# Token routing in 16 bits in two halves, and another order of the first weight units, statistics, norms and scales

## The chip, the cores and the metric

The kernel runs on 1 core of one Trainium2 chip. The metric is the device time of one execution in microseconds (us), as the median of the runs shown. The engines are TensorE (PE in the profile), VectorE (DVE), ScalarE (ACT), GpSimd (POOL) and SyncE (SP), which only issues transfers here.

## What is computed

2048 tokens of width 512 pass two residual steps. Both begin with a layer norm of x.

```python
tid = clip(token_ids, 0, 24999); expert = minimum(tid // 6250, 3)
for e in range(4):          # hidden = layernorm(x); Wg = Wu = Wd = ctx, 4 x 512 x 512
    g = silu(einsum('bsd,fd->bsf', hidden, ctx[e]))
    u = einsum('bsd,fd->bsf', hidden, ctx[e])
    y = einsum('bsf,df->bsd', g * u, ctx[e])
    out = where(expert == e, y, out)
x = x + tanh(g_xattn) * out
x = x + tanh(g_ffn) * int8_linear(layernorm(x), weight, bias)
```

int8_linear rounds each row of x and of the weight to 8 bits by its own largest magnitude, multiplies the integers, scales the result back and adds the bias.

## The kernel before

**Routing.** The 2048 tokens are sorted by expert into 16 tiles of 128 places. From the counts of ids, VectorE computes each token's place (slot, L893). Its lower seven bits are the lane in a tile, the rest the tile. Two one-hot tables of these (tile_hot L902, lane_hot L907) and the token numbers are multiplied so that 16 small matmuls (L796) give the token number of each place: tile_tok, the product of tile_hot and token numbers, is made by GpSimd (L330). row_of (L920) holds these numbers, and GpSimd's indirect transfers fetch the rows by it, one tile of 128 rows each (gather, L335).

**Weight units.** Each expert's 512 x 512 matrix is turned by TensorE in two units of 8 turns of 128 x 128 (unit, L649), so there are units 0 to 7. A turned unit is split into two 16-bit parts. ACT writes the high part (unit_high, L473), VectorE the low one (unit_low, L956). Both need the expert's scale: ACT squares and sums the matrix (square, L466; squares 0 and 1 are the halves of expert 0, and 2 to 4 belong to experts 1 to 3), TensorE adds over the partitions (norm, L658 to L664), and VectorE makes a power of two of it (norm, L947 and L950). A unit's bank in PSUM comes free with its low part, so later units wait on unit_lo.

**Tiles.** For tiles 0 to 3, VectorE computes the statistics of a gathered tile (x_stats, L963 to L969). For the later ones ACT does (x_sum L480, x_square L486 and L491). GpSimd raises to the power -0.5 and normalizes (x_rstd L344, x_norm L353). TensorE turns the tile (turn_x, L669), ACT takes the high and VectorE the low 16-bit half (x_high L497, x_low L977). Beyond tile 5 the turning is done by transfers.

**Pairs.** The main loop runs over J = 19 pairs of a tile and an expert, one in each step. Pair j has its first product (12 matmuls of 512 columns, L702 to L704), silu (ACT, L515), the product with the ungated half (gated, VectorE, L1107), a turn of the result (turn_a, TensorE), its high and low halves (a_high L528, a_low L1120), and the second product (L727 to L732). This one is added to the tile by VectorE (first_residual, L1064). Step s has first product s and second product s - 1. From pair 6 on transfers turn the result. The second residual step follows some steps later: statistics, scaling, rounding, an int8 product (L774), and an indirect transfer that writes the rows out (L396, L400).

**What sets the order.** The order is written by hand. Every engine has a block of its own, executes its instructions in the order written, and waits on semaphores. The route semaphore counts VectorE's steps of the routing. Ahead of the loop stand a few calls for the first units and tiles; inside, `if s == 0` and the like place further units. ACT's first calls are:

```python
            square(0)
            square(1)
            square(2)
            for n in range(4):
                unit_high(n)
            square(3)
            x_high(0)
```

keep_warm(n) (L621) issues n matmuls of 512 columns whose result nobody reads. SyncE waits for gather 0 before it loads expert 3 (L272), and for gather 3 before the second step's weight (L274).

## Time and profile before

| what | us |
|---|---|
| median of 3 runs | 162.84 (162.77 to 163.19) |
| the profiled execution's own time | 162.82 |
| its span | 160.9 |
| PE busy | 145.5 (90%) |
| DVE busy | 121.7 (76%) |
| ACT busy | 102.4 (64%) |
| POOL busy | 112.7 (70%) |

The span is the time from the first to the last instruction of the profiled execution; its own time has 1.9 us more around it. Times in the rows count from the start of the span. Busy times of engines overlap, and a row's number in brackets is idle time of the engine ahead of the row, with the instruction that ended it.

### The profile page before, as it was taken

What the parts mean: (1) busy time and instruction counts of PE and PEld (TensorE: products, weight loads), DVE (VectorE), ACT (ScalarE), POOL (GpSimd) and SP (SyncE); (2) the same over time, 40 slices, a digit from 0 to 9 for tenths busy, and PEclk for the clock granted to TensorE, in tenths of its full rate; (3) what the DMA queues carried; (4) which work ended last, traced back from release to release, by engine and by line L of the source; (5) the groups of instructions that cost most, each with busy time, mean ns of one, the idle gap of its engine ahead of it and who ended that gap; (6) DMA issues with size and microseconds to landing.
All of it is one profiled execution on the core that took longest, in us unless ns stands there. A gap on an engine that the chain in (4) does not pass through costs nothing.

```text
span 160.9 us, 2988 instructions
## 1 busy us (share of the span) xinstructions
PE 145.5 (90%) x795; PEld 76.2 (47%) x804; DVE 121.7 (76%) x260; ACT 102.4 (64%) x205; POOL 112.7 (70%) x140
## 2 busy tenths in 40 slices
PE   6896789999997999999999999999999999999900
PEld 2484445555552555444444444444444444466400
DVE  4736789879586757798888988988768777799930
ACT  6958849598784698769778787654544545534400
POOL 6342677787839634359999999959559598888640
PEclk9999999999999999999999999999999999999995
DMA  4897649675794697446997977977754744815040
GB/s 173 312 311 197 251 93 351 174 219 145 225 367 133 187 202 267 96 82 91 123 124 139 135 107 128 143 110 135 102 79 75 109 76 58 127 10 126 2 164 32
DMA packets 32303, 24.05 MB, mean 150 GB/s; under 512 B 24736, under 2 KB 24736, under 8 KB 32288
## 3 DMA queue, kind: packets, MB, share of 16 engines
q1 hardware_dynamic: 28816, 15.47, 38.3%
q0 software_dynamic: 3328, 8.39, 27.5%
q8 instruction: 7, 0.11, 0.3%
q14 instruction: 8, 0.07, 0.1%
q10 hardware_dynamic: 144, 0.01, 0.1%
HBM read 9.71 MB, written 8.39 MB: 112 GB/s over the span
## 4 chain that ended last, share of the span: by engine, by line
PE 68%; DVE 17%; issue 4%; POOL 3%; ACT 3%; DVEq 1%; POOLq 0%; ACTq 0%
PE ps_ya L727 9%; PE ps_h L702 9%; PE ps_h L704 9%; PE ps_ya L732 9%; PE ps_h L703 9%; PE ps_ya L728 9%; PE ps_ya L774 7%; DVE wt L956 4%; PE ps_q L761 2%; PE ps_x L621 2%; POOL out_dram L400 2%; DVE ffn_max L1149 1%; DVE sil L1107 1%; ACT wt L473 1%; DVE a_t L1120 1%
## 5 line engine op out<-in xcount | busy, mean ns | idle before, releaser
L702 PE MATMUL ps_h<-wt,x_t 128*128 (+1 forms) x76 | 28.8, 379 | 0.5 <-DVE x_t L977 0.5
L703 PE MATMUL ps_h<-wt,x_t 128*128 (+1 forms) x76 | 28.8, 379 | 0.0
L704 PE MATMUL ps_h<-wt,x_t 128*128 (+1 forms) x76 | 28.8, 379 | 0.0
L727 PE MATMUL ps_ya<-wt,a_t 128*128 (+1 forms) x72 | 27.3, 379 | 1.2 <-DVE a_t L1120 1.1
L728 PE MATMUL ps_ya<-wt,a_t 128*128 (+1 forms) x72 | 27.3, 379 | 0.0
L396 POOL DMA_INDIRECT out_dram<-ctx_sb,row_of x12 | 22.0, 1830 | 2.3 <-issue 2.3
L1064 DVE SCALAR_TENSOR_TENSOR xg<-ps_ya,y_coef,xg 128x512 f32 (+1 forms) x18 | 13.5, 750 | 11.5 <-PE ps_ya L732 9.8
L335 POOL DMA_INDIRECT xg<-in_x_dram,row_of x16 | 16.1, 1004 | 6.2 <-issue 3.8
L732 PE MATMUL ps_ya<-wt,a_t 128*128 (+1 forms) x72 | 18.6, 379 | 0.0
L534 ACT ACTIVATE ctx_sb<-xg,mv 128x512 f32<-128x512 f32 x16 | 11.5, 721 | 11.1 <-DVE mv L1080 9.3
L344 POOL TENSOR_TENSOR rs<-ve,half 128x1 f32<-128x1 f32 x16 | 12.0, 751 | 9.2 <-DVE ve L967 5.0
L383 POOL TENSOR_TENSOR rs<-ve,half 128x1 f32<-128x1 f32 x16 | 9.0, 564 | 12.6 <-ACT ve L538 12.6
L353 POOL TENSOR_SCALAR xn<-xg,nm,rs 128x512 f32<-128x512 f32 x16 | 14.0, 877 | 2.0 <-POOL rs L344 0.4
L1087 DVE TENSOR_REDUCE amax<-ctx_sb 128x1 f32<-128x512 f32 x16 | 11.0, 685 | 5.6 <-ACT ctx_sb L534 5.6
L388 POOL TENSOR_TENSOR ctx_sb<-ctx_sb,xg 128x512 f32<-128x512 f32 x12 | 15.2, 1264 | 0.0
L515 ACT ACTIVATE sil<-ps_h,inv_h_bits 128x512 f32<-128x512 f32 x17 | 11.7, 687 | 4.6 <-PE ps_h L704 3.8
L774 PE MATMUL ps_ya<-ffn_t,q 128*128 128x512 bf16 x52 | 13.8, 379 | 0.5
L548 ACT ACTIVATE q<-ps_q 128x512 bf16<-128x512 int16 x15 | 8.8, 588 | 8.5 <-PE ps_q L761 8.5
L524 ACT ACTIVATE a_nat<-sil 128x512 f16<-128x512 f32 x12 | 7.6, 630 | 10.3 <-DVE sil L1107 10.3
L1107 DVE SCALAR_TENSOR_TENSOR sil<-ps_h,a_bits,sil 128x512 f32<-128x512 f32 x17 | 12.7, 749 | 0.8 <-ACT sil L515 0.8
L727 PEld LDWEIGHTS ps_ya<-wt,a_t 128*128 128x128 f16 x72 | 7.0, 98 | 10.3 <-DVE a_t L1120 2.2
L378 POOL TENSOR_SCALAR ctx_sb<-ctx_sb,rtot 128x512 f32<-128x512 f32 x15 | 10.2, 683 | 2.0 <-DVE rtot L1096 2.0
(177 smaller groups left out, 305.1 us busy)
## 6 DMA issues: line engine op xcount, KB each, us to landing
out_dram<-bias_row SPq DMA_DIRECT2D x4, 1024.0 KB, 5.8
ctx_sb<-in_ctx_dram SPq DMA_DIRECT2D x3, 1024.0 KB, 8.4
ctx_sb<-in_ctx_dram SPq DMA_DIRECT2D x2, 512.0 KB, 3.9
ffn_sb<-in_L_ffn_weight_dram SPq DMA_DIRECT2D x1, 1024.0 KB, 6.2
a_t<-a_nat SPq DMA_TRANSPOSE x24, 3.4
xg<-in_x_dram,row_of POOLq DMA_INDIRECT x16, 3.7
bias_in<-in_L_ffn_bias_dram SPq DMA_DIRECT2D x1, 256.0 KB, 6.4
out_dram<-ctx_sb,row_of POOLq DMA_INDIRECT x16, 5.5
```

The costliest lines, as they stand in the source:

```text
L335: gp.indirect_dma_start(xg[:, t, :], None, x_rows, bass.IndirectOffsetOnAxis(ap=row_of[:, t:t + 1], axis=0))\
L353: gp.tensor_scalar(xn[t % 2][:, :], xg[:, t, :], nm1[:, t:t + 1], rs1[:, t:t + 1], ALU.add, ALU.mult).then_inc(R["xn"], 1)
L388: gp.tensor_tensor(o_[i % 4], yt[i % 2], xg[:, i, :], ALU.add).then_inc(R["o"], 1)
L396: gp.indirect_dma_start(out_rows, rows, o_[i % 4], None, bounds_check=N - 1, compute_op=ALU.add).then_inc(scattered[i % 4], 16)
L702: pe.matmul(to, x_hi, hi, start=(k == 0), stop=False)
L703: pe.matmul(to, x_lo, hi, start=False, stop=False)
L704: mm = pe.matmul(to, x_hi, lo, start=False, stop=(k == K - 1))
L727: pe.matmul(ps_y, a_hi, w_at(e0, 0, k, 0, D), start=(k == 0), stop=False)
L728: pe.matmul(ps_y, a_hi, w_at(e0, 1, k, 0, D), start=False, stop=False)
L732: mm = pe.matmul(ps_y, a_t[b][:, 1, k * P:(k + 1) * P], w_at(e0, 0, k, 0, D), start=False, stop=(k == K - 1))
L774: mm = pe.matmul(to, q_[i % 2][:, c * P:(c + 1) * P], ffn_t[:, c, cols], start=(c == 0), stop=(c == K - 1))
L1107: dve.scalar_tensor_tensor(out=sil[b][:, :], in0=h, scalar=by, in1=sil[b][:, :], op0=ALU.mult, op1=ALU.mult)\
```

## The change

It does three things.

1. Routing. lane and tile_of become one tile, spot, cast in one piece to 16 bits. iota_tile, token_no, tile_hot and tile_tok are 16-bit tiles with the tile number as the outer and the token column as the inner index (iota_tile is written out for all 16 columns). VectorE compares the lanes in two halves of 8 columns, and between them makes tile_tok, which was GpSimd's. TensorE's small matmuls start behind tile_tok and wait for the second half after the eighth.
2. Another order on ACT, VectorE and TensorE, in the calls ahead of the loop and in steps 0 to 2.
3. Other counts of warm-up matmuls: 5 instead of 8 ahead of the routing's matmuls, 4 behind unit 3 where 4 stood before and 8 behind it, and 3 new ones on the other half of ps_h ahead of the first product.

VectorE ahead of the loop, from the low half of unit 0 on. w_bits is an expert's scale, gathered0 the arrival of tile 0, ps_u, ps_h and ps_ya are the banks of units 0, 1 and 2. Before:

```order
L956 SCALAR_TENSOR_TENSOR wt<-ps_u,w_bits,wt 128x1024 [waits unit_hi]
L947 TENSOR_SCALAR norm_e<-ps_q 128x1 [waits norm_pe]
L950 TENSOR_SCALAR w_bits<-norm_e 128x1 [waits normed]
L956 SCALAR_TENSOR_TENSOR wt<-ps_h,w_bits,wt 128x1024 [waits unit_hi]
L963 BN_STATS bn<-xg 128x6 [waits gathered0]
L965 BN_AGGR mv<-bn 128x2 [waits bn1_done]
L967 TENSOR_SCALAR ve<-mv 128x1 [waits mv1_done]
L969 TENSOR_SCALAR nm<-mv 128x1
L956 SCALAR_TENSOR_TENSOR wt<-ps_ya,w_bits,wt 128x1024 [waits unit_hi]
L963 BN_STATS bn<-xg 128x6 [waits gathered1]
L965 BN_AGGR mv<-bn 128x2 [waits bn1_done]
```

Now:

```order
L973 SCALAR_TENSOR_TENSOR wt<-ps_u,w_bits,wt 128x1024 [waits unit_hi]
L980 BN_STATS bn<-xg 128x6 [waits gathered0]
L982 BN_AGGR mv<-bn 128x2 [waits bn1_done]
L984 TENSOR_SCALAR ve<-mv 128x1 [waits mv1_done]
L986 TENSOR_SCALAR nm<-mv 128x1
L973 SCALAR_TENSOR_TENSOR wt<-ps_h,w_bits,wt 128x1024 [waits unit_hi]
L980 BN_STATS bn<-xg 128x6 [waits gathered1]
L982 BN_AGGR mv<-bn 128x2 [waits bn1_done]
L984 TENSOR_SCALAR ve<-mv 128x1 [waits mv1_done]
L986 TENSOR_SCALAR nm<-mv 128x1
L964 TENSOR_SCALAR norm_e<-ps_q 128x1 [waits norm_pe]
L967 TENSOR_SCALAR w_bits<-norm_e 128x1 [waits normed]
```

The statistics of tiles 0 and 1 have moved ahead of the low halves of units 1 and 2, and the norm of expert 1 (norm_pe) behind both statistics.

ScalarE ahead of the loop, from the second half of expert 0's square (ctx_in4) to the first silu. The rows that write ffn_round are squares, those that write wt are high halves. Before:

```order
L466 ACTIVATE ffn_round,sq_sum<-ctx_sb 128x1024 [waits squared,ctx_in4]
L466 ACTIVATE ffn_round,sq_sum<-ctx_sb 128x2048 [waits squared,ctx_in1]
L473 ACTIVATE wt<-ps_u,w_bits 128x1024 [waits unit_t,w_scaled]
L473 ACTIVATE wt<-ps_h,w_bits 128x1024 [waits unit_t,w_scaled]
L473 ACTIVATE wt<-ps_ya,w_bits 128x1024 [waits unit_t,w_scaled]
L473 ACTIVATE wt<-ps_u,w_bits 128x1024 [waits unit_t,w_scaled]
L466 ACTIVATE ffn_round,sq_sum<-ctx_sb 128x2048 [waits squared,ctx_in2]
L497 ACTIVATE x_t<-ps_x 128x512 [waits xT_done]
L563 ACTIVATE gates<-gates 128x2 [waits gates_in]
L473 ACTIVATE wt<-ps_ya,w_bits 128x1024 [waits unit_t,w_scaled]
L515 ACTIVATE sil<-ps_h,first_bits 128x512 [waits first_scaled,h_done]
```

Now:

```order
L460 ACTIVATE ffn_round,sq_sum<-ctx_sb 128x1024 [waits squared,ctx_in4]
L467 ACTIVATE wt<-ps_u,w_bits 128x1024 [waits unit_t,w_scaled]
L467 ACTIVATE wt<-ps_h,w_bits 128x1024 [waits unit_t,w_scaled]
L460 ACTIVATE ffn_round,sq_sum<-ctx_sb 128x2048 [waits squared,ctx_in1]
L491 ACTIVATE x_t<-ps_x 128x512 [waits xT_done]
L467 ACTIVATE wt<-ps_ya,w_bits 128x1024 [waits unit_t,w_scaled]
L467 ACTIVATE wt<-ps_u,w_bits 128x1024 [waits unit_t,w_scaled]
L460 ACTIVATE ffn_round,sq_sum<-ctx_sb 128x2048 [waits squared,ctx_in2]
L559 ACTIVATE gates<-gates 128x2 [waits gates_in]
L509 ACTIVATE sil<-ps_h,first_bits 128x512 [waits first_scaled,h_done]
```

The high halves of units 0 and 1 stand ahead of expert 1's square, tile 0's high half (x_t) ahead of units 2 and 3, and unit 4 is gone into the loop.

TensorE between unit 2 and the first product. Before:

```order
L664 MATMUL ps_q<-sq_sum,ones_f 128x1 [waits squared,normed,consts]
L621 MATMUL ps_x<-warm,minus_ones 128x512 [waits route]
L621 MATMUL ps_x<-warm,minus_ones 128x512 x3
L649 MATMUL ps_u<-ident,ctx_sb 128x128 [waits unit_lo,ctx_in1]
L649 MATMUL ps_u<-ident,ctx_sb 128x128 x7
L621 MATMUL ps_x<-warm,minus_ones 128x512 x8
L669 MATMUL ps_x<-ident,xn 128x128 [waits route,xn_done]
L669 MATMUL ps_x<-ident,xn 128x128 x3
L664 MATMUL ps_q<-sq_sum,ones_f 128x1 [waits squared,normed,consts]
L649 MATMUL ps_ya<-ident,ctx_sb 128x128 [waits unit_lo,ctx_in2]
L649 MATMUL ps_ya<-ident,ctx_sb 128x128 x7
L702 MATMUL ps_h<-wt,x_t 128x512 [waits xlo_done,unit_lo,pairs]
```

Now:

```order
L654 MATMUL ps_u<-ident,ctx_sb 128x128 [waits unit_lo,ctx_in1,route]
L654 MATMUL ps_u<-ident,ctx_sb 128x128 x7
L626 MATMUL ps_x<-warm,minus_ones 128x512 x4
L674 MATMUL ps_x<-ident,xn 128x128 [waits route,xn_done]
L674 MATMUL ps_x<-ident,xn 128x128 x3
L669 MATMUL ps_q<-sq_sum,ones_f 128x1 [waits squared,normed,consts]
L626 MATMUL ps_h<-warm,minus_ones 128x512 [waits unit_lo]
L626 MATMUL ps_h<-warm,minus_ones 128x512 x2
L707 MATMUL ps_h<-wt,x_t 128x512 [waits xlo_done,unit_lo,pairs]
```

Unit 3 is no longer behind expert 1's norm, expert 2's norm and unit 4 have moved behind the first product, and fewer warm-up matmuls stand between.

The diff:

```diff
@@ -52,20 +52,20 @@
-        lane = sb("lane", [P, C], i32)
-        lane_f = sb("lane_f", [P, C], f16)
-        tile_of = sb("tile_of", [P, C], i32)
+        spot = sb("spot", [P, 2, C], i32)
+        spot_f = sb("spot_f", [P, 2, C], f16)
         iota_lane = sb("iota_lane", [P, P, C], f16)
-        iota_tile = sb("iota_tile", [P, T], f32)
-        token_no = sb("token_no", [P, C], f32)
+        iota_tile = sb("iota_tile", [P, T, C], f16)
+        token_no = sb("token_no", [P, C], f16)
-        tile_hot = sb("tile_hot", [P, C, T], f32)
-        tile_tok = sb("tile_tok", [P, C, T], f16)
+        tile_hot = sb("tile_hot", [P, T, C], f16)
+        tile_tok = sb("tile_tok", [P, T, C], f16)
...
@@ -306,7 +306,7 @@
             gp.iota(iota_row[:, :], [[1, P]], base=0, channel_multiplier=0,
                     allow_small_or_imprecise_dtypes=True).then_inc(consts, 1)
-            gp.iota(iota_tile[:, :], [[1, T]], base=0, channel_multiplier=0,
+            gp.iota(iota_tile[:, :, :], [[1, T], [0, C]], base=0, channel_multiplier=0,
                     allow_small_or_imprecise_dtypes=True).then_inc(consts, 1)
             gp.iota(token_no[:, :], [[1, C]], base=0, channel_multiplier=C,
@@ -324,12 +324,6 @@
             gp.wait_ge(consts, IDENT)
             gp.tensor_copy(ident_bf[:, :], ident[:, :]).then_inc(consts, 1)
-
-            gp.wait_ge(consts, TOKEN_NO)
-            gp.wait_ge(route, TILE_HOT)
-            gp.tensor_tensor(tile_tok[:, :, :], tile_hot[:, :, :],
-                             token_no[:, :].unsqueeze(2).to_broadcast([P, C, T]), ALU.mult)\
-              .then_inc(tile_tokened, 1)
 
             def gather(t):
@@ -554,14 +548,15 @@
             square(0)
             square(1)
+            unit_high(0)
+            unit_high(1)
             square(2)
-            for n in range(4):
-                unit_high(n)
+            x_high(0)
+            unit_high(2)
+            unit_high(3)
             square(3)
-            x_high(0)
             act.wait_ge(gates_in, 32)
             act.activation(gates[:, 2:4], gates[:, 0:2], ACT.Tanh).then_inc(tanh_done, 1)
-            unit_high(4)
 
             for s in range(J):
@@ -571,6 +566,11 @@
                 if 0 < s < BY_DMA - 1:
                     x_high(s + 1)
+                if s == 1:
+                    square(4)
+                if s == 2:
+                    x_square(4)
+                    x_sum(5)
                 if 0 <= s - 5 < T:
                     x1_centre(s - 5)
@@ -585,19 +585,24 @@
                 if s == 0:
                     x_high(1)
+                    unit_high(4)
                     unit_high(5)
-                    square(4)
                 if s == 1:
+                    x_sum(4)
                     unit_high(6)
                 if s == 2:
                     unit_high(7)
+                if s == 2:
+                    x_sum(6)
                 for t in normed_at(s + 1):
-                    x_square(t)
+                    if t > 4:
+                        x_square(t)
                 for t in normed_at(s):
                     if t >= BY_DMA:
                         x_high(t)
                 for t in normed_at(s + 2):
-                    x_sum(t)
+                    if t > 6:
+                        x_sum(t)
                 if s == 2:
                     act.wait_ge(ffn_in, 32)
@@ -633,7 +638,7 @@
               .then_inc(counted, 1)
 
-            keep_warm(8)
+            keep_warm(5)
 
             def unit(n):
@@ -790,10 +795,11 @@
                           start=True, stop=True).then_inc(ffn_turned, 1)
 
-            pe.wait_ge(tile_tokened, 1)
-            pe.wait_ge(route, LANE_HOT)
+            pe.wait_ge(route, TILE_TOK)
             for c in range(C):
-                mm = pe.matmul(ps_x[:, 0:T], lane_hot[:, :, c], tile_tok[:, c, :], start=(c == 0),
+                if c == C // 2:
+                    pe.wait_ge(route, LANE_HOT_1)
+                mm = pe.matmul(ps_x[:, 0:T], lane_hot[:, :, c], tile_tok[:, :, c], start=(c == 0),
                                stop=(c == C - 1))
             mm.then_inc(slotted, 1)
@@ -801,14 +807,14 @@
             unit(1)
             unit(2)
+            pe.wait_ge(route, ROW_OF)
+            unit(3)
+            keep_warm(4)
+            turn_x(0)
             norm(1)
-            pe.wait_ge(route, ROW_OF)
-            keep_warm(4)
-            unit(3)
-            keep_warm(8)
-            turn_x(0)
-            norm(2)
-            unit(4)
+
+            pe.wait_ge(unit_lo, 2)
+            keep_warm(3, ps_h[:, D:2 * D])
             pe.wait_ge(pairs, PAIR_TI)
 
@@ -821,10 +827,9 @@
                 if s == 0:
                     turn_x(1)
+                    norm(2)
+                    unit(4)
                     unit(5)
-                if s == 1:
-                    norm(3)
-                    unit(6)
                 if s == 2:
                     unit(7)
@@ -835,6 +840,9 @@
                 if 0 < s < J - 1:
                     second_product(s - 1, e[s - 1])
+                if s == 1:
+                    norm(3)
+                    unit(6)
                 if s == J - 1:
 
@@ -893,19 +901,28 @@
                    .then_inc(route, 1)
             dve.wait_ge(route, SLOT)
-            dve.tensor_scalar(lane[:, :], slot[:, :], P - 1, None, ALU.bitwise_and).then_inc(route, 1)
-            dve.tensor_scalar(tile_of[:, :], slot[:, :], 7, None, ALU.arith_shift_right).then_inc(route, 1)
-            dve.wait_ge(route, LANE)
-            dve.tensor_copy(lane_f[:, :], lane[:, :]).then_inc(route, 1)
+            dve.tensor_scalar(spot[:, 0, :], slot[:, :], P - 1, None, ALU.bitwise_and).then_inc(route, 1)
+            dve.tensor_scalar(spot[:, 1, :], slot[:, :], 7, None, ALU.arith_shift_right).then_inc(route, 1)
             dve.wait_ge(route, TILE_OF)
-            dve.wait_ge(consts, IOTA_TILE)
-            dve.tensor_tensor(tile_hot[:, :, :], iota_tile[:, :].unsqueeze(1).to_broadcast([P, C, T]),
-                              tile_of[:, :].unsqueeze(2).to_broadcast([P, C, T]), ALU.is_equal)\
+            dve.tensor_copy(spot_f[:, :, :], spot[:, :, :]).then_inc(route, 1)
+
+            def lanes(h):
+                cols = slice(h * (C // 2), (h + 1) * (C // 2))
+                dve.tensor_tensor(lane_hot[:, :, cols], iota_lane[:, :, cols],
+                                  spot_f[:, 0, cols].unsqueeze(1).to_broadcast([P, P, C // 2]), ALU.is_equal)\
+                   .then_inc(route, 1)
+
+            dve.wait_ge(route, SPOT_F)
+            dve.wait_ge(consts, TOKEN_NO)
+            dve.tensor_tensor(tile_hot[:, :, :], iota_tile[:, :, :],
+                              spot_f[:, 1, :].unsqueeze(1).to_broadcast([P, T, C]), ALU.is_equal)\
                .then_inc(route, 1)
-            dve.wait_ge(route, LANE_F)
             dve.wait_ge(lanes_set, 1)
-            dve.tensor_tensor(lane_hot[:, :, :], iota_lane[:, :, :],
-                              lane_f[:, :].unsqueeze(1).to_broadcast([P, P, C]), ALU.is_equal).then_inc(route, 1)
+            lanes(0)
+            dve.wait_ge(route, TILE_HOT)
+            dve.tensor_tensor(tile_tok[:, :, :], tile_hot[:, :, :],
+                              token_no[:, :].unsqueeze(1).to_broadcast([P, T, C]), ALU.mult).then_inc(route, 1)
+            lanes(1)
 
 
@@ -1004,16 +1021,16 @@
             pair_table()
             unit_low(0)
+            x_stats(0)
+            unit_low(1)
+            x_stats(1)
             norm(1)
-            unit_low(1)
-            x_stats(0)
+            x_low(0)
+            x_stats(2)
             unit_low(2)
-            x_stats(1)
-            x_low(0)
             unit_low(3)
+            next_scales()
             norm(2)
-            x_stats(2)
-            next_scales()
 
             def pair_scales():
@@ -1156,11 +1173,13 @@
             tile = [0] * J
             for s in range(J):
+                if s == 2:
+                    a_low(1)
                 if 0 <= s - 2 < J:
                     first_residual(s - 2, tile[s - 2])
                 if 0 <= s - 5 < T:
                     x1_stats(s - 5)
-                if 0 < s and s - 1 not in A_DMA:
+                if 2 < s and s - 1 not in A_DMA:
                     a_low(s - 1)
                 if s == 0:
@@ -1178,14 +1197,14 @@
                 if s == 0:
                     unit_low(4)
+                    a_low(0)
                     unit_low(5)
                 if s == 1:
                     norm(3)
+                    pair_scales()
                     unit_low(6)
                 if s == 2:
                     unit_low(7)
-                if s == 1:
-                    pair_scales()
                 if s == 0:
                     masks()
```

## Rows read from the trace of the kernel before

**Rows 1.** The page's summed chain that ended last: share of the span by engine.

```profile
PE 68%; DVE 17%; issue 4%; POOL 3%; ACT 3%; DVEq 1%; POOLq 0%; ACTq 0%
```

**Rows 2.** Busy time by stage (count), clock, DMA share, GB/s: 50 to 100 us.

```profile
50.00:100.00 50.00, 48.90 (x259) 24.10 (x263) 41.38 (x76) 39.85 (x93) 38.00 (x44) 1.00 0.75 135
```

**Rows 3.** Timeline of PE: start, length in us, then what; the wait at 50.94.

```profile
50.94 0.39 PE L727 MATMUL ps_ya<-wt,a_t 128*128 x1 [1.08 <-DVE a_t L1120]
```

**Rows 4.** Timeline of all engines, routing, first gather, SyncE's next load.

```profile
5.33 0.17 DVE L899 CAST lane_f<-lane 128x16 f16<-128x16 int32 x1
...
5.42 0.42 DVE L902 TENSOR_TENSOR tile_hot<-iota_tile,tile_of 128x256 f32<-128x256 f32 x1
...
5.75 1.22 DVE L907 TENSOR_TENSOR lane_hot<-iota_lane,lane_f 128x2048 f16<-128x2048 f16 x1
...
5.99 1.46 POOL L330 TENSOR_TENSOR tile_tok<-tile_hot,token_no 128x256 f16<-128x256 f32 x1 [2.77 <-DVE tile_hot L902]
...
7.51 1.16 PE L796 MATMUL ps_x<-tile_tok,lane_hot 128*128 128x16 f16 x16 [0.41 <-POOL tile_tok L330]
...
8.70 0.17 DVE L920 CAST row_of<-ps_x 128x16 int32<-128x16 f32 x1 [1.18 <-PE ps_x L796]
...
9.84 1.18 POOL L335 DMA_INDIRECT xg<-in_x_dram,row_of  x1 [2.39 <-DVE row_of L920]
...
13.70 0.38 SPq L272 DMA_DIRECT2D ctx_sb<-in_ctx_dram  x1
```

**Rows 5.** Timeline of DVE: low half of unit 1 and what follows.

```profile
14.71 1.27 DVE L956 SCALAR_TENSOR_TENSOR wt<-ps_h,w_bits,wt 128x1024 f16<-128x1024 f32 x1
...
15.90 0.68 DVE L963 BATCH_NORM_STATS2 bn<-xg 128x6 f32<-128x512 f32 x1
...
16.97 1.27 DVE L956 SCALAR_TENSOR_TENSOR wt<-ps_ya,w_bits,wt 128x1024 f16<-128x1024 f32 x1
```

**Rows 6.** Timeline, the serial way to the first product.

```profile
17.85 0.77 POOL L353 TENSOR_SCALAR xn<-xg,nm,rs 128x512 f32<-128x512 f32 x1 [0.19 <-POOL rs L344]
...
18.67 0.66 PE L669 MATMUL ps_x<-ident,xn 128*128 128x128 f32 x4 [1.19 <-POOL xn L353]
...
19.99 0.69 DVE L977 TENSOR_TENSOR x_t<-ps_x,x_t 128x512 f16<-128x512 f32 x1 [0.68 <-ACT x_t L497]
...
20.83 0.38 PE L702 MATMUL ps_h<-wt,x_t 128*128 128x512 f16 x1 [0.46 <-DVE x_t L977]
```

**Rows 7.** Timeline of ACT: square of expert 1, high half of unit 0.

```profile
10.22 1.91 ACT L466 ACTIVATE ffn_round<-ctx_sb 128x2048 bf16<-128x2048 f32 x1 [1.97 <-DMA ctx_sb<-in_ctx_dram]
...
12.13 1.09 ACT L473 ACTIVATE wt<-ps_u,w_bits 128x1024 f16<-128x1024 f32 x1
```

**Rows 8.** The chain in order of time: a unit's eight turns.

```profile
10.04 0.87 PE ps_h L649 x8
```

**Rows 9.** Groups of the page: mean ns of a silu and of its product.

```profile
L515 ACT ACTIVATE sil<-ps_h,inv_h_bits 128x512 f32<-128x512 f32 x17 | 11.7, 687 | 4.6 <-PE ps_h L704 3.8
...
L1107 DVE SCALAR_TENSOR_TENSOR sil<-ps_h,a_bits,sil 128x512 f32<-128x512 f32 x17 | 12.7, 749 | 0.8 <-ACT sil L515 0.8
```

**Rows 10.** Timeline of PE: turn behind first product 0; first products 1, 3.

```profile
23.42 0.60 PE L669 MATMUL ps_x<-ident,xn 128*128 128x128 f32 x4
...
26.30 0.39 PE L702 MATMUL ps_h<-wt,x_t 128*128 x1
...
41.05 0.38 PE L702 MATMUL ps_h<-wt,x_t 128*128 x1
```

**Rows 11.** Timeline of ACT, step 2: unit high 7 to a_high(2).

```profile
37.59 1.11 ACT L473 ACTIVATE wt<-ps_u,w_bits 128x1024 f16<-128x1024 f32 x1 [0.24 <-PE ps_u L649]
...
40.68 0.61 ACT L480 ACTIVATE unread<-xg 128x512 bf16<-128x512 f32 x1
...
41.90 0.57 ACT L528 ACTIVATE a_t<-ps_h 128x512 f16<-128x512 f32 x1
```

**Rows 12.** Timeline of PE: the eight warm-up matmuls ahead of the routing.

```profile
4.14 2.96 PE L621 MATMUL ps_x<-warm,minus_ones 128*128 128x512 bf16 x8
```

6 lines of the change are left out of this document (3 added, 3 removed).

## The prediction

> **What bounds the kernel now.** I read the summed chain of waits first: TensorE holds 68% of the way to the end, VectorE 17% [rows 1]. The stages say where TensorE has no slack: from 50 to 100 us it is busy 48.90 of 50.00 us [rows 2], and the idle time there is the 1.08 us before second product 3 at 50.94 [rows 3]. So what moves the first products moves the end by as much, unless TensorE gets more work or more waits behind it. Third, the timeline of the first 24 us, where the change lies. Token routing ends with the matmuls of L796, which start 0.06 after GpSimd's product of 256 elements ends at 7.45; row_of follows at 8.70, the first gather is issued 0.97 behind its end (8.87 to 9.84) and has landed when SyncE goes on at 13.70 [rows 4]. But its statistics start only at 15.90, as VectorE is in the low half of unit 1 from 14.71 [rows 5]. From there the way is serial: statistics, GpSimd's norm at 17.85, turn 18.67, high half, low half 19.99, first product 20.83 [rows 6]. More than 2 us of it is order, not data.
>
> **Routing.** A 16-bit comparison of 2048 elements takes 1.22 us, a 32-bit one of 256 takes 0.42 [rows 4]. With a fixed 0.15 both fit: 0.53 and 1.04 ns an element. So 256 elements in 16 bits are 0.28 long and 1024 are 0.68. The next instruction starts 0.08 ahead of an end (1.27 long, 1.19 to the next [rows 5]), so they take 0.20 and 0.60. The cast, now behind both parts of the slot, moves from 5.33 [rows 4] to 5.41. Then tile one-hot 5.62, first half of the lanes 5.82, product with the token number 6.42 to 6.70, second half 6.62 to 7.30. The 16 matmuls take 1.16 in all, 0.065 apart [rows 4]: eight from 6.76, eight from 7.36, last end 8.01. row_of at 8.04 instead of 8.70: **0.66 earlier**. Bounds of the half-width comparison, whose rows are 8 elements of 16: 0.60 (same types and operation, hence nearest, and taken), or the 32-bit rate of 1.04 ns, 1.13 each. By the latter row_of comes at 9.11, 1.07 later than in my sum.
> The Trainium skill, "VectorE: DVE Perf Modes" (The DRAIN you can't avoid), says that the next instruction doesn't start before the pipe is empty, which speaks against splitting; by it the halves would need 1.36, not 1.20, and row_of would come some 0.2 later. The 1.19 behind a 1.27 long instruction [rows 5] doesn't show it, so I keep 0.60.
>
> **Up to the first product.** Now ACT takes square(2) first, which waits for its DMA until 10.22 and lasts 1.91, then the high half of unit 0 at 12.13 [rows 7]. Turned is unit 0 by 10.04 [rows 8]. In the new order high 0 and 1 start at 10.08 and 11.08 (1.09 long [rows 7], 1.00 to the next), square(2) runs 12.08 to 13.99. VectorE: low 0 ends by 12.5, and statistics 0 start at the landing, 13.70 - 0.66 = 13.04. That is 2.86 ahead of 15.90, and norm, turn, high and low half follow at the old distances [rows 6]: turn 15.82, low half 17.14, first product **17.97**, not 20.83. Nothing else reaches that far: low 1 runs 14.12 to 15.3 and statistics 1 (1.07 to the next [rows 5]) to 16.4, norm(1) 16.62 to 16.95, and ACT is free from 14. So unit high 2 and 3, now behind norm(1), slip to 17.0 and 18.0, and square(3) to 19.0.
>
> **What goes back.** norm(2) and unit(4) filled TensorE's wait before the first product and now stand behind it: 0.87 for a unit [rows 8], 0.15 for the norm. From here I go forward with the same spacings (0.08 to 0.1 less than an instruction's length, silu 0.69 and gated 0.75 long [rows 9], four turns 0.44, a first product 20.83 to 23.42 = 2.59 [rows 6, 10]). square(3) and Tanh hold silu(0) until 21.03 (its input is there at 20.72), gated(0) starts 22.00. TensorE: turn_x(1) 20.56, norm(2) 21.08, unit(4) 21.25, unit(5) 22.12, turn_a(0) 22.99, a wait of 0.06 for the low half of tile 1 (22.65 to 23.34), turn_x(2) 23.49, first product 1 at 23.95. It was 26.30 [rows 10], so 2.35 of 2.86 are left. Then it grows: second product 0 at 26.54 (a_low(0), now between low 4 and low 5, ends 26.18), norm(3) and unit(6) behind it, turns 30.17, first product 2 at 31.05; unit(7) 33.64; second product 1 34.51, ready since a_low(1), now right behind low 6, ends 33.54 and the residual 34.2; first product 3 at **37.97**, against 41.05 [rows 10]: 3.08 earlier.
> Next late is ACT in step 2. From unit high 7 to a_high(2) it is busy for 4.31 us (37.59 to 41.90), and it gets one more sum of 0.61 [rows 11]. Unit high 7 can start at 34.76, so a_high(2) starts 39.68, a_low(2) ends 40.98 and second product 2 starts 41.08, 0.52 after TensorE is ready. This costs nothing: the wait before 50.94 was 1.08 long [rows 3] and hangs from first product 3 (silu, gated, the weight's maximum, value load, residual, a_low(3)), a chain that keeps its order. It moves by 3.08 and swallows the 0.52.
> At nothing I put: GpSimd's gathers and norms (tile_tok, 1.46 [rows 4], is off its queue, the rest moves with its inputs); SyncE's loads, which wait for gathers 0 and 3 and come earlier; the iota of 256 elements, done microseconds ahead of its use. Behind 50.94 every engine keeps its order under a full TensorE.
>
> **Sum.** 162.82 (the profiled execution; the median of the runs is 162.84) - 3.08 = 159.7 us.
>
> **Rivals.** *A smaller gain, 0.5 to 0.7 less, 160.2 to 160.4.* Three ways: the gather's transfer is held up by the context loads and lands no earlier than 13.70 (0.66); the 0.52 isn't swallowed; or TensorE is still at its lower level while it routes. Eight warm-up matmuls of 512 columns take 2.96 from 4.14 on [rows 12], 0.37 each, between 0.427 at 1.2 GHz and 0.216 (2.59 by 12 [rows 10]) at 2.4: the level rose among them, and three of them go. At 1.2 GHz a weight load of 128 columns is worth 0.107 instead of 0.053, over the last matmuls of the routing some 0.5. Against: the five left end near 6.3, where the rise must have been by 2.96 = 5.5 x 0.427 + 2.5 x 0.216 or so.
> *One-hot at the 32-bit rate:* 160.8. For it: short rows. Against: the broadcast operand's inner row is 16 already.
> *The clock falls, slower than before.* Of the warm-up matmuls 3 and 8 go and 3 come, and from 14.3 to 17.97 TensorE has a turn, a norm and three warm-ups, 1.3 of 3.7 us. If the first product starts at 1.2 GHz, its 12 matmuls take 5.12 instead of 2.59, the turns 0 and 1 0.88 and units 4 and 5 1.74 more: 5.15, so 164.9. It decides from 3.08 lost, so the low level would have to hold through the first product and turn_x(1). Against: TensorE waits in this stretch now too, 1.19 before the turn and 0.46 before the first product [rows 6], which then runs at the higher level.
> The Trainium skill, "TensorE: Matmul & The Clock Gate" (What's actually happening), speaks for this rival: throttled is the default state, and activity releases it. By that, fewer warm-up matmuls are what can bring the low level back.
> *The gain is given back:* a later wait on an engine that doesn't move grows to 3 us, 162.8. GpSimd would be it, with 15 gathers ahead of the weight's rounding; but its share from 50 to 100 us is 38.00 of 50.00 [rows 2], so it catches up.
>
> **How the numbers follow.** Forecast (159.3 to 160.1) 0.50; smaller gain 0.25; one-hot at the 32-bit rate 0.10; more gain than computed (under 159.3) 0.06; given back 0.04; clock 0.05. A measurement of this kernel tells about 0.3% (0.5 us) from no change. Faster 0.91, same 0.04, slower 0.05. Range 159.2 to 161.0: the first three cases, 0.85, with the one-hot's bound.
>
> **What would show it.** Two lane one-hots of about 0.68 and a tile one-hot of 0.28; row_of near 8.04; first gather near 9.2; statistics 0 near 13.05, right at the landing; first products 0, 1 and 3 at 18.0, 24.0 and 38.0; second product 2 behind a wait of 0.5 and second product 3 near 47.9 with some 0.6 to 0.8 of wait ahead. I am wrong if the half one-hots take over 1 us, if statistics 0 wait for something other than the gather, if the first product's matmuls are 0.427 apart, or if a wait beyond 50 us is new.

## The result, and the profile after

| | before | changed |
|---|---|---|
| median of 8 runs each on one chip, us | 162.89 (162.27 to 163.26) | 161.09 (160.27 to 162.21) |
| the profiled execution's own time, span | 162.82, 160.9 | 160.27, 158.2 |

The ratio is 0.9895, 95% interval 0.9861 to 0.9929: 1.8 us faster by the medians, where 3.1 were forecast. The forecast, 159.7, lies below every run of the changed kernel, and the measured median lies just above the forecast's range. The two profiled executions stand 2.55 apart. So there are two questions: whether the steps came about, and why the profiled pair shows more than the medians. Ratios, here and below, leave out executions over 1.5% above the fastest of their kernel (the traced one of order_only is one), while medians and ranges hold all.

The page of the changed kernel, whole span: totals by engine, the granted clock in 40 slices, and the chain that ended last.

```profile
PE 145.2 (92%) x796; PEld 77.0 (49%) x796; DVE 121.7 (77%) x262; ACT 101.9 (64%) x205; POOL 111.5 (70%) x139
...
PEclk9968999999999999999999999999999999999985
...
PE 69%; DVE 10%; ACT 6%; issue 5%; POOL 3%; DMA 2%; DVEq 1%; ACTq 0%; POOLq 0%
```

VectorE's share of the way to the end fell from 17% [rows 1] to 10%, while ACT's rose from 3% to 6%, and a transfer, which had no share before, has 2%. That is the first gather. The chain in order of time, from 9.21 to 13.09 us:

```profile
9.21 3.88 DMA xg<-in_x_dram,row_of
```

So the front of the changed kernel hangs from a transfer where it hung from engines before. The timeline of the changed kernel, 5 to 18 us, cut to the steps of the prediction:

```profile
5.40 0.18 DVE L907 CAST spot_f<-spot 128x32 f16<-128x32 int32 x1
5.62 0.29 DVE L917 TENSOR_TENSOR tile_hot<-iota_tile,spot_f 128x256 f16<-128x256 f16 x1
5.83 0.68 DVE L911 TENSOR_TENSOR lane_hot<-iota_lane,spot_f 128x1024 f16<-128x1024 f16 x1
6.43 0.28 DVE L923 TENSOR_TENSOR tile_tok<-tile_hot,token_no 128x256 f16<-128x256 f16 x1
6.63 0.68 DVE L911 TENSOR_TENSOR lane_hot<-iota_lane,spot_f 128x1024 f16<-128x1024 f16 x1
...
8.09 0.17 DVE L937 CAST row_of<-ps_x 128x16 int32<-128x16 f32 x1 [0.38 <-PE ps_x L802]
...
9.21 1.15 POOL L329 DMA_INDIRECT xg<-in_x_dram,row_of  x1 [5.72 <-DVE row_of L937]
...
10.08 1.92 PE L654 MATMUL ps_h<-ident,ctx_sb 128*128 128x128 f32 x8
10.39 1.11 ACT L467 ACTIVATE wt<-ps_u,w_bits 128x1024 f16<-128x1024 f32 x1 [2.14 <-PE ps_u L654]
...
13.12 0.69 DVE L980 BATCH_NORM_STATS2 bn<-xg 128x6 f32<-128x512 f32 x1 [0.30 <-DMA xg<-in_x_dram,row_of]
...
15.90 0.66 PE L674 MATMUL ps_x<-ident,xn 128*128 128x128 f32 x4 [0.85 <-POOL xn L347]
...
17.22 0.69 DVE L994 TENSOR_TENSOR x_t<-ps_x,x_t 128x512 f16<-128x512 f32 x1 [0.17 <-ACT x_t L491]
...
18.06 0.38 PE L707 MATMUL ps_h<-wt,x_t 128*128 128x512 f16 x1 [0.72 <-DVE x_t L994]
```

The reader sees both halves of the lane one-hot at 0.68 (forecast 0.68) and the tile one-hot at 0.29 (0.28), row_of at 8.09 (8.04) and the first gather at 9.21. Statistics 0 start at the landing, 13.12 (13.04), where before they started 2.2 behind it [rows 4, 5]. First product 0 is at 18.06 (17.97). One row is new: unit 1's eight turns last 1.92, where a unit before took about half of that [rows 8]. Behind these slow turns ACT's high halves of units 0 and 1 start at 10.39 and 12.10 and the square of expert 1 at 13.11 (forecast 10.08, 11.08 and 12.08); none of these is on the way to the first product.

TensorE's rows at second products 2 and 3 of the changed kernel:

```profile
41.21 0.39 PE L732 MATMUL ps_ya<-wt,a_t 128*128 x1 [0.32 <-DVE a_t L1137]
...
48.19 0.39 PE L732 MATMUL ps_ya<-wt,a_t 128*128 x1 [0.75 <-DVE a_t L1137]
```

They are at 41.21 (forecast 41.08) and 48.19 (47.9), the second against 50.94 before [rows 3]: 2.75 earlier. From there to the end it is 110.0 us in both executions (160.9 - 50.94 and 158.2 - 48.19), and in this pair nothing is given back.

### The profile page after: what moved, and what is told of

The parts are those of the page before. It is cut to its first block, busy times and chain, and to the rows that moved or that the text cites. A ratio compares the mean times of both kernels' runs of the same rounds, so it can differ in the third digit from the quotient of the medians.

```text
span 158.2 us, 2979 instructions
## 1 busy us (share of the span) xinstructions
PE 145.2 (92%) x796; PEld 77.0 (49%) x796; DVE 121.7 (77%) x262; ACT 101.9 (64%) x205; POOL 111.5 (70%) x139
## 4 chain that ended last, share of the span: by engine, by line
PE 69%; DVE 10%; ACT 6%; issue 5%; POOL 3%; DMA 2%; DVEq 1%; ACTq 0%; POOLq 0%
PE ps_ya L732 9%; PE ps_h L707 9%; PE ps_ya L737 9%; PE ps_h L709 9%; PE ps_h L708 9%; PE ps_ya L733 9%; PE ps_ya L779 7%; DMA xg<-in_x_dram,row_of 2%; PE ps_q L766 2%; PE ps_x L626 2%; POOL out_dram L394 2%; DVE ffn_max L1166 1%; ACT unread L480 1%; PE ps_u L654 1%; PE ps_h L674 1%
## 5 line engine op out<-in xcount | busy, mean ns | idle before, releaser
L377 POOL TENSOR_TENSOR rs<-ve,half 128x1 f32<-128x1 f32 x16 | 8.9, 558 | 12.7 <-ACT ve L532 12.7
L779 PE MATMUL ps_ya<-ffn_t,q 128*128 128x512 bf16 x60 | 15.4, 379 | 0.0
L518 ACT ACTIVATE a_nat<-sil 128x512 f16<-128x512 f32 x12 | 7.6, 630 | 10.3 <-DVE sil L1124 10.3
L1124 DVE SCALAR_TENSOR_TENSOR sil<-ps_h,a_bits,sil 128x512 f32<-128x512 f32 x17 | 12.7, 749 | 0.0
L709 PEld LDWEIGHTS ps_h<-wt,x_t 128*128 (+1 forms) x76 | 7.4, 98 | 8.9
```

Of the source, the lines that this page charges most:

```text
L709: mm = pe.matmul(to, x_hi, lo, start=False, stop=(k == K - 1))
L779: mm = pe.matmul(to, q_[i % 2][:, c * P:(c + 1) * P], ffn_t[:, c, cols], start=(c == 0), stop=(c == K - 1))
```

## The experiments

The kernels of a group ran on one chip. Its kernel before had a median of 162.83 (29 runs) in the first group, 162.31 (23) in the second, 161.71 (1) in the third and 162.87 (11) in the fourth. Each ratio is to the kernel before of its group. Times of different groups can't be set side by side: warm_fill has 160.48 in the second group and 161.28 in the fourth, at ratios of 0.9897 and 0.9900.

**The changed kernel once more** (first group, no edit).

> The changed kernel once more, for a second trace of it. Clock theory: its time varies because TensorE's low level (1.2 GHz) lies at another place before 20 us in each execution; the times spread over 160.2 to 162.3, more than the kernel before (162.3 to 163.3), and this trace shows the low level at another place than 9.4 to 12.9 us, with a first product start or a span that differs from 18.06 and 158.2 by what the low matmuls cost. Transfer theory: the spread comes from the gathers; then the landing of gather 0 (SyncE's next load at 13.11 in the first trace) differs, and matmuls are equally fast.

Measured: 161.26 (160.32 to 162.59, 12 runs), ratio 0.9908 (0.9874 to 0.9943). The traced execution has a span of 159.9, 1.7 over the first one. Its waits of TensorE, one row for each kind (in total, times, longest):

```profile
PE ps_ya L737 <- DMA a_t<-a_nat: 1.3, 2, 1.0
PE ps_ya L732 <- DVE a_t L1137: 0.9, 2, 0.5
```

The first kind is not in the first trace: second products waited for the transfers that turn a_nat, for 0.28 near 102 us and here:

```profile
140.16 0.60 PE L737 MATMUL ps_ya<-wt,a_t 128*128 x2 [1.01 <-DMA a_t<-a_nat]
```

So what the medians show and the first trace does not is in other executions, and two things are candidates: TensorE's low level (1.2 GHz, a granted clock of 0.5 in the trace), and these waits.

**Warm-up matmuls.** warm_more (first group) puts the 4 ahead of unit 3 and 8 behind it, as they stood before; warm_fill (second group) fills TensorE's waits nearly up. warm_none (first group) takes the 5, the 4 and the 3 away. The edit of warm_more; warm_fill has 11 and 7 in place of its 8 and 5:

```diff
-            keep_warm(5)
+            keep_warm(6)
...
-            unit(3)
             keep_warm(4)
+            unit(3)
+            keep_warm(8)
...
-            keep_warm(3, ps_h[:, D:2 * D])
+            keep_warm(5, ps_h[:, D:2 * D])
```

> More warm-up matmuls where TensorE waits: 6 not 5 ahead of the routing, 4 between units 2 and 3, 8 not 4 behind unit 3, 5 not 3 ahead of the first product. Clock theory: no low level after 6.5 us, smaller spread, median 159.6 to 160.3, at or under the lowest time of the changed kernel. Transfer theory: same median as the changed kernel, 161.1, and the same spread. If warm-ups at 1.2 GHz get in the way of turn_x(0), 161 to 162.

> The changed kernel without the 5, 4 and 3 warm-up matmuls between the counts and the first product (the first 6 stay). Clock theory: longer at 1.2 GHz, the low level reaches into the first product: 162 to 165, clock mean lower or first product's matmuls 0.427 apart. Transfer theory: 161.1, no change.

> Still more warm-ups than warm_more: 6, 4, 11 and 7. Clock theory: hardly any execution with a low level behind 10 us, so none whose first product is slow; median 160.2 to 160.6 and few spans over 159.5. Rival (the warm-ups hold up turn_x(0) and the first product): first product at 18.4 or later in every execution and a median over 161.

Measured: warm_more 160.90 (6 runs), ratio 0.9865 (0.9818 to 0.9912); warm_none 161.91 (12), 0.9914 (0.9881 to 0.9947); warm_fill 160.48 (6), 0.9897 (0.9857 to 0.9936). By these ratios neither more nor fewer warm-up matmuls are told apart from the changed kernel (0.9908 in the first group), and warm_none's median lies under the 162 to 165 expected. In the traces of warm_more and warm_fill no matmul from 8 us on is at the low level, and the spans are 158.2 and 158.3. In warm_none the low level falls into the first product. Its TensorE rows:

```profile
18.55 0.38 PE L706 MATMUL ps_h<-wt,x_t 128*128 128x512 f16 x1 [1.38 <-DVE x_t L991]
...
19.56 0.63 PE L707 MATMUL ps_h<-wt,x_t 128*128 128x512 f16 x1
19.98 0.63 PE L708 MATMUL ps_h<-wt,x_t 128*128 128x512 f16 x1
20.41 0.63 PE L706 MATMUL ps_h<-wt,x_t 128*128 128x512 f16 x1
...
22.82 0.60 PE L673 MATMUL ps_x<-ident,xn 128*128 128x128 f32 x4
```

From 19.56 on the matmuls are 0.42 apart, the 1.2 GHz level, and turn_x(1) comes 4.27 behind the start of the product, where 2.59 were counted: 1.7 us. Second product 3 is at 50.02, 1.83 later than in the first trace, with a first product that also began 0.49 later.

**The order alone and the routing alone.** order_only (first group) is the kernel before with the new order and its warm-ups, but 8 ahead of the routing and the 32-bit routing of before. routing_only (second group) is the kernel before with the 16-bit routing.

> The new order and the new counts behind unit 3, with the old routing (GpSimd's product, one lane one-hot, 8 warm-ups ahead). By my sum statistics 0 start at the old landing 13.70, first product at 18.6 to 18.7, so 2.2 to 2.4 faster than before in an execution without a low level: 160.5. Clock theory: the 8 warm-ups keep the level up past 9.4, smaller spread and a median of 160.5 to 161, at or under the changed kernel's 161.1 in spite of the slower routing. Transfer theory: 0.66 above the changed kernel: 161.7.

> Only the routing part (16 bits, two halves, product on VectorE, 5 warm-ups), all else in the old order. Sum: row_of 8.09 and gather 0 landed 13.1, but statistics 0 stay behind the low half of unit 1 at 15.9, so the first product stays at 20.8: 162.8, no change. Rival: the earlier gathers take the whole way along and it gains 0.66: 162.2.

Measured: order_only 161.24 (160.26 to 163.29, 12 runs), ratio 0.9893 (0.9859 to 0.9928); routing_only 161.90 (161.25 to 163.22, 12), 0.9986 (0.9956 to 1.0015). Within the width of these intervals, some 0.6 us, the new order alone gives what the whole change gives, and the routing alone nothing that can be measured: its statistics 0 are at 16.14, though the gather landed by 13.31. In that trace the low level lies over units 0 to 2, and first product 0 (21.07) is 11.6 behind the square of expert 1 (9.44), 1.0 more than in the kernel before: in the old order the low level costs more there. That 8 warm-ups keep the level up was wrong. The windows of order_only (busy PE, PEld, DVE, ACT and POOL, then the granted clock, the DMA share and GB/s) show it falling over the first product in an execution of 160.6. Its executions lie in two groups of six, with spans 158.2 to 158.7 and 159.9 to 161.3; none of the shorter ones was traced:

```profile
12.00:16.00 4.00, 1.88 (x11) 1.22 (x12) 2.89 (x7) 2.14 (x3) 2.26 (x4) 1.00 0.72 188
16.00:20.00 4.00, 2.89 (x13) 1.42 (x14) 3.49 (x12) 2.92 (x4) 3.44 (x5) 0.81 0.90 326
20.00:24.00 4.00, 4.00 (x21) 2.27 (x20) 2.78 (x9) 2.70 (x5) 2.73 (x4) 0.76 0.70 227
```

**The wait before second product 2** (sum_back, second group) puts ACT's sum of tile 6 back ahead of silu(2).

```diff
                     x_sum(5)
+                    x_sum(6)
...
-                if s == 2:
-                    x_sum(6)
```

> The changed kernel with the sum of tile 6 on ACT back in step 1, as before. By my sum the wait before second product 2 (0.32 in the trace) is gone and the one before second product 3 is longer by as much, as that one hangs from first product 3 at 38.1: second product 3 at 48.2 as before, time unchanged at 161.1 to 161.3. Rival (the 0.32 is lost for good): 0.3 faster, 160.8.

Measured: 161.15 (160.17 to 162.24, 10 runs), ratio 0.9928 (0.9895 to 0.9961), beside 160.48 of warm_fill in that group, in which the changed kernel itself was not timed. The wait of 0.32 is gone and second product 3 is at 47.91, but the time isn't lower; the trace has another wait for a transfer:

```profile
139.79 0.61 PE L736 MATMUL ps_ya<-wt,a_t 128*128 x2 [1.51 <-DMA a_t<-a_nat]
```

**The kernel before, three times, and the changed one twice more** (second and third group, one execution each).

> The kernel before once more, for a second trace. Clock theory: its clock mean in other executions is 0.97 to 0.99, so a low level may show, but not inside the first product, as the 8 warm-ups behind unit 3, norm(2) and unit(4) keep TensorE at work; span 160.4 to 161.2, first product near 20.8. If the waits for the DMA turns (1.01 and 0.28 in the second trace of the changed kernel) are chance and not of the change, this trace may have them as well.

> The changed kernel once more, for the place of TensorE's low level and for waits on transfers of turned results. Theory (new order carries both spreads): a stretch with matmuls 0.427 apart before the first product's end, and in about every second trace a wait of 0.5 us or more for a_t<-a_nat between 95 and 145 us. Rival (waits for transfers are chance and belong to neither order): no such wait here, or one in a trace of the kernel before as well. Span 158.2 with the low level over units 0 to 2 and no such wait, 159.9 with either.

> The kernel before once more. Theory: no wait over 0.3 us for a_t<-a_nat between 95 and 145 us, and no matmuls 0.427 apart between 13 us and the end of first product 0; first product 0 at 20.8 or 19.9, as the load of expert 1's matrix lands late or early. Rival (chance): a wait of 0.5 us or more for a_t<-a_nat.

> As the first changed kernel of this job: theory, a wait of 0.5 us or more for a_t<-a_nat in about every second trace; rival, as often in the kernel before. Span 158.2 without, 159 to 160 with a wait or with the low level in the first product.

> As the first kernel before of this job: theory, no wait over 0.3 us for a_t<-a_nat between 95 and 145 us, span 160.2 to 160.9; rival, such a wait, and a span of 161 or more.

Measured: before 162.15, 162.00 and 162.39, the changed kernel 160.73 and 160.32. No trace of the kernel before has a wait over 0.3 for a transfer of that kind, nor had these two of the changed one. But the kernel before was not the same kernel twice in its front. Expert 1's square starts when its matrix has landed; of before_again it is

```profile
9.29 1.91 ACT L466 ACTIVATE ffn_round<-ctx_sb 128x2048 bf16<-128x2048 f32 x1 [1.05 <-DMA ctx_sb<-in_ctx_dram]
```

and, in before_look3:

```profile
9.26 1.91 ACT L466 ACTIVATE ffn_round<-ctx_sb 128x2048 bf16<-128x2048 f32 x1 [1.01 <-DMA ctx_sb<-in_ctx_dram]
...
19.88 0.38 PE L702 MATMUL ps_h<-wt,x_t 128*128 128x512 f16 x1 [0.45 <-DVE x_t L977]
...
49.71 0.39 PE L727 MATMUL ps_ya<-wt,a_t 128*128 x1 [0.81 <-DVE a_t L1120]
```

All traces of the two kernels, in us. "Released" is the square's start before, and the start of statistics 0 in the changed kernel.

| execution | released | first product 0 | between | second product 3 | from there to the end | span |
|---|---|---|---|---|---|---|
| before, forecast from it | 10.22 | 20.83 | 10.61 | 50.94 | 110.0 | 160.9 |
| before_again | 9.29 | 19.91 | 10.62 | 49.73 | 110.5 | 160.2 |
| before_look3 | 9.26 | 19.88 | 10.62 | 49.71 | 110.2 | 159.9 |
| before_look4 | 9.62 | 20.37 | 10.75 | 50.20 | 110.1 | 160.3 |
| changed, first | 13.12 | 18.06 | 4.94 | 48.19 | 110.0 | 158.2 |
| changed_again | 13.38 | 18.32 | 4.94 | 48.27 | 111.6 | 159.9 |
| changed_look3 | 13.63 | 18.60 | 4.97 | 48.27 | 110.3 | 158.6 |
| changed_look4 | 13.63 | 18.57 | 4.94 | 48.35 | 110.0 | 158.3 |
| changed_t5 | 13.70 | 18.64 | 4.94 | 48.68 | 110.3 | 159.0 |

In the kernel before the first product hangs from that square: the distance is 10.6 to 10.8 in all four. The forecast's execution is the one in which the matrix landed last. But that goes with the group: the matrix landed at 9.7 to 10.3 in eight of the nine traces of the first pair, the first and the fourth group (9.3 in warm_none), and at 9.0 to 9.6 in all eight of the second and third, where the kernel before is some 0.5 faster. So the forecast's execution was an ordinary one of its group, and the other three traces of the kernel before stand for another kind.

In the changed kernel the first product hangs from statistics 0, and these from two things. In changed_again and changed_t5 the gather landed late, at 13.37 and 13.70. The gather's landing doesn't go by its issue. Expert 2's matrix is the last of the loads issued at the start (2.31):

| execution | gather 0 issued | expert 2's matrix landed | gather 0 landed |
|---|---|---|---|
| before, forecast from it | 9.84 | 12.9 | 13.7 |
| before_again, before_look3, before_look4 | 10.20 to 10.24 | 12.4 to 12.6 | 13.7 to 13.8 |
| changed, first | 9.21 | 12.4 | 13.1 |
| changed_again | 9.24 | 12.7 | 13.4 |
| changed_look3 | 9.62 | 12.5 | 13.2 |
| changed_look4 | 9.64 | 12.4 | 13.1 |
| changed_t5 | 9.24 | 13.0 | 13.7 |

In the changed kernel the gather lands about 0.7 behind that matrix in all five, whether it was issued at 9.21 or at 9.64. Of changed_t5 the chain has, from the same issue as in the first trace, 0.56 more:

```profile
9.24 4.44 DMA xg<-in_x_dram,row_of
```

That speaks for a gather held up by the weight loads, but no kernel with the loads moved was run to show it. In changed_look3 and changed_look4 it landed by 13.19, but the low level lay over unit 0. Rows of changed_look3, units 0 and 1, the high and low half of unit 0, and statistics 0 of tile 0:

```profile
9.24 1.95 PE L654 MATMUL ps_u<-ident,ctx_sb 128*128 128x128 f32 x8
10.98 1.91 PE L654 MATMUL ps_h<-ident,ctx_sb 128*128 128x128 f32 x8
11.28 1.12 ACT L467 ACTIVATE wt<-ps_u,w_bits 128x1024 f16<-128x1024 f32 x1 [3.04 <-PE ps_u L654]
12.43 1.28 DVE L973 SCALAR_TENSOR_TENSOR wt<-ps_u,w_bits,wt 128x1024 f16<-128x1024 f32 x1 [1.64 <-ACT wt L467]
...
13.19 0.38 SPq L272 DMA_DIRECT2D ctx_sb<-in_ctx_dram  x1
13.63 0.68 DVE L980 BATCH_NORM_STATS2 bn<-xg 128x6 f32<-128x512 f32 x1
```

The unit takes 1.95, the high half starts 0.9 later than the 10.39 of the first trace (0.4 of it because the unit itself starts later), the low half ends at 13.7, and the statistics stand behind it on VectorE. The low level is not of the new order alone: in before_look4 unit 1's turns last 1.92 too, and the first product is at most 0.15 later for it.

**The two candidates on one chip** (fourth group). changed_t5 is the changed kernel, warm_fill_t5 is warm_fill. fill_no_scatter is warm_fill without the 12 indirect transfers that add finished rows to the output: GpSimd copies one column in their place, so only the last four tiles are written.

```diff
-                    gp.indirect_dma_start(out_rows, rows, o_[i % 4], None, bounds_check=N - 1,
-                                          compute_op=ALU.add).then_inc(scattered[i % 4], 16)
+                    gp.tensor_copy(left_out[:, :], half[:, :]).then_inc(skipped[i % 4], 1)
```

> The changed kernel, timed beside the next one on the same chip. Clock theory: its executions fall into two groups, spans near 158.3 (low level over the first units) and near 160 (low level over first product 0), with mean clocks between 0.96 and 0.98; median of the times 160.9 to 161.3. Rival (the spread comes from waits on transfers alone): it has the same median as the next kernel, within 0.2 us.

> More warm-up matmuls (6, 4, 11 and 7 in place of 5, 0, 4 and 3). Clock theory: the group near 160 goes, median 0.4 to 0.8 us lower than the changed kernel's on this chip. Rival: within 0.2 us of the changed kernel. What is left of its spread, spans 158.0 to 159.3, would be waits on transfers of turned results.

> The kernel with more warm-up matmuls, and the 12 scatters that add rows to the output left out (GpSimd copies one column instead; only the last four tiles are written). Theory (these scatters hold up the transfers that turn a_nat): no wait of 0.2 us or more for a_t<-a_nat in the trace, and executions within 0.4 us of each other at the low end, spans 157.8 to 158.2. Rival (the turning transfers vary by themselves): the spread stays over 1 us, and about every second trace of the new order still has a wait of 0.5 us near 100 to 141 us.

Measured: changed_t5 160.89 (160.26 to 161.79), ratio 0.9873 (0.9839 to 0.9907); warm_fill_t5 161.28 (160.19 to 162.60), 0.9900 (0.9853 to 0.9947); fill_no_scatter 160.64 (159.51 to 161.77), 0.9859 (0.9819 to 0.9899); 6 runs each. More warm-ups win nothing that six runs can show, so that half of the clock theory falls: they don't keep the low level away. Windows of warm_fill_t5:

```profile
8.00:12.00 4.00, 3.68 (x25) 3.64 (x24) 2.23 (x11) 1.55 (x4) 2.14 (x3) 0.71 0.97 320
12.00:16.00 4.00, 3.95 (x24) 2.96 (x24) 3.13 (x7) 2.82 (x3) 2.22 (x3) 0.87 0.76 221
```

The earlier trace of the same kernel has 1.00 in both. Once the units are late, the eleven warm-ups (2.38 at 0.216 each) stand ahead of the turn, which starts at 17.26 instead of 15.9, and first product 0 at 19.36. The two slowest executions of this kernel, spans 160.7 and 160.9, have mean clocks of 0.961 and 0.960, the fastest, 158.1, has 0.987. The changed kernel shows the same: of its 28 executions six have a mean clock of 0.964 or less, and a median span of 159.9, while the other 22 have 158.85. So a part of its slower executions had more of the low level than any traced one (0.967 at the least). Where it lay in them no trace shows.

fill_no_scatter had no wait for a transfer in its trace. The rows of the turning transfers issued from 128 to 141 us give their number and the median from issue to landing. Of changed_again:

```profile
a_t<-a_nat SPq DMA_TRANSPOSE x4, 4.1
```

and of fill_no_scatter:

```profile
a_t<-a_nat SPq DMA_TRANSPOSE x4, 2.4
```

Over all 24 turning transfers of an execution the median is 2.4 in fill_no_scatter and 3.2 in warm_fill_t5, the same kernel with the scatters. So the scatters lengthen the turning transfers. But its executions still spread from 157.5 to 159.8, the slowest with the lowest mean clock (0.963), so the waits for transfers are not the whole spread. And changed_t5 does not fall into two groups: its spans are 158.2, 158.3, three times 159.0, and 159.7.

## Why the prediction was right and wrong

**Right.** The kernel was bound where the text said, and in the profiled execution every dated step on the way to the products came within 0.2 us of its row up to second product 2, and second product 3 within 0.3 (ACT's first high halves and square, off that way, were 0.3 to 1.0 late); the 0.52 ahead of second product 2 was 0.32 and cost nothing, and 0.75 were left ahead of second product 3 (forecast 0.6 to 0.8). The half one-hots took 0.68 each, not the 32-bit rate. Behind 50 us nothing was given back to GpSimd or another engine. The Trainium skill, "VectorE: DVE Perf Modes" (The DRAIN you can't avoid), has the next instruction start only when the pipe is empty, and adds that one that isn't held starts earlier; the halves start 0.80 apart with an instruction of 0.28 between them that itself starts 0.60 behind a 0.68 long one, so the trace decides for the overlap.

**Wrong: the sum, 162.82 - 3.08 = 159.74.** Two of its steps failed: "statistics 0 start at the landing, 13.70 - 0.66 = 13.04", and the waits put at nothing in "Behind 50.94 every engine keeps its order under a full TensorE". The first execution of the changed kernel is 0.53 over the sum: 0.33 at second product 3 (48.19 where 50.94 - 3.08 = 47.86 was counted), 0.15 more around the span (2.07 instead of 1.92), the rest behind 50 us. The five traced ones have a mean of 160.88, 1.14 over it: 0.5 at second product 3 (48.35), 0.5 behind it, two thirds of that from changed_again, and 0.15 around the span, where the 1.92 was itself low (over 64 executions of the kernel before it has a median of 2.1). The median of the result, 161.09, is another 0.2 higher. These things stand behind that.

1. *The landing of the gather, and one execution taken for all.* Statistics 0 started at 13.12, 13.38, 13.63, 13.63 and 13.70, on average 0.45 later than 13.04. The gather was issued 0.6 earlier than in the starting execution, or 0.2 in changed_look3 and changed_look4, but it lands some 0.7 behind expert 2's matrix, and that came at 12.4 to 13.0. This is the first way of the rival *smaller gain*, the transfer held up by the loads. It came in full in changed_t5, in part in changed_again, and hardly in the first trace, where the matrix landed early. In changed_look3 and changed_look4 it was the low level over unit 0 that made the 13.63.

   The starting side varies as well. "That is 2.86 ahead of 15.90": the 15.90 [rows 5] hung from ACT's square at 10.22 [rows 7], again the landing of a DMA, which in three other executions came 0.6 to 1.0 earlier. There second product 3 is at 49.71 to 50.20, so between these and the changed kernel's 48.19 to 48.68 about 1.5 is gained, where 2.75 stood between the first two. But those three are of the other kind of landing. In the three sets of runs that have a ratio of the changed kernel, the matrix landed as late as in the starting execution, in eight of nine traces. So this doesn't explain the medians of the result. The row itself said that 1.97 of wait ended on a DMA, and the step took its time for a constant.
2. *TensorE's level in the front.* The rival had it at one price, 5.15 us, with a chance of 0.05, on the condition that it hold through the first product and turn_x(1). It comes more often and costs less. Over the units it costs the changed kernel 0 to 0.5, through the low half ahead of statistics 0; in the first product 1.7 (warm_none). All five traces of the changed kernel (and one of four of the kernel before) have it over the units and none in the product, so it explains 0.5 in changed_look3 and changed_look4 and not changed_again, the slowest of the five. For the longest of the executions without a trace the mean clocks speak for it. The granted clock (the column behind the five engines) of the first trace of the changed kernel:

```profile
8.00:12.00 4.00, 3.66 (x22) 3.64 (x22) 1.92 (x11) 1.36 (x3) 2.18 (x3) 0.67 0.92 312
12.00:16.00 4.00, 3.15 (x21) 2.40 (x21) 3.63 (x7) 3.00 (x3) 2.25 (x3) 0.90 0.75 205
16.00:20.00 4.00, 3.28 (x18) 1.63 (x19) 3.49 (x12) 3.41 (x4) 3.55 (x5) 1.00 0.78 285
```

It falls while TensorE turns units without a pause. The Trainium skill, "TensorE: Matmul & The Clock Gate" (What's actually happening), has the throttled level as the default, which activity releases. By that, more warm-ups should keep it away; warm_fill_t5 had it in spite of them, as its windows above show (0.71 and 0.87).
3. *Waits in the loop.* The text let every engine keep its order "under a full TensorE" behind 50.94 and counted no wait for transfers. Four of eleven traces with the new order (changed_again, warm_none, order_only, sum_back) have one of 0.47 to 1.51 between 135 and 141 us for a transfer that turns a_nat; of five with the old order (the four of before and routing_only) none has one over 0.2. In changed_again they are 1.3 of the 1.7 by which its span is over the first one's. Without the scatters the transfers land sooner. Whether the waits belong to the new order or to chance is open: a scatter was issued 0.46 behind the turning transfer near it in traces with and without a wait, and eleven and five traces don't tell.

How the 0.8 between the first execution and the median divides among the three in the executions without a trace stays open: the mean clock marks a part of the long ones, and neither more warm-ups nor the missing scatters remove them.

Over all 28 runs of the changed kernel the median is 161.03, over 72 of before 162.72: 1.7 us. The rival *smaller gain*, 160.2 to 160.4, was nearest by number, and by mechanism its first way; the other two did not come about.

One more step was taken for a constant. Between first product 3 and second product 3 lies VectorE's residual, which waits for values to be loaded behind the weight's maximum. The wait is 1.61 in the execution that the forecast started from and 1.33 to 1.34 in the three others of the kernel before, 1.76 in the first trace of the changed kernel and 1.31 in changed_look3. That is why first product 0 of changed_look3 is 0.54 later than in the first trace and second product 3 only 0.08. It isn't swallowing a late front: in the kernel before, the longest wait stands in the execution with the latest front. What sets it was not tried. It has 0.15 of the 0.33 that the first execution missed at second product 3. The starting execution, then the first trace of the changed kernel:

```profile
49.53 0.75 DVE L1064 SCALAR_TENSOR_TENSOR xg<-ps_ya,y_coef,xg 128x512 f32 x1 [1.61 <-issue]
...
46.78 0.75 DVE L1081 SCALAR_TENSOR_TENSOR xg<-ps_ya,y_coef,xg 128x512 f32 x1 [1.76 <-issue]
```

## What to carry to other kernels

Before a sum is made against one execution, ask of each row ahead of the change which waits ended on a DMA: their times vary from run to run and from group to group, so take them from several traces. And where a change issues a transfer earlier, ask which other transfers are still under way before moving its landing by the same amount. And give a rival that has a place (the low level here) a price for each place it can lie in.
